# Reciprocal rows by one transpose, weight splits placed anew, and a reordered passage to the feed-forward part

## The diff under test

The reciprocals are widened on ScalarE to 32 equal columns per head, and one transpose takes the place of four small matmuls. The splits of Wq, Wk, Wv, Wo and of the first four W tiles change engine or place. One run of warm transposes goes. In the passage, the third output tile has another PSUM bank, some copies come before maxima and exponentials, and GpSimd's additions to x2 follow the u splits.

```diff
 # buffers and places
-WARM_X, WARM_ADA, WARM_PROJ = 58, 6, 14
+WARM_X, WARM_ADA = 58, 6
-    ps_o = [ps_x, ps_x, ps_pT[0], ps_x]
+    ps_o = [ps_x, ps_x, ps_s[3], ps_x]
-    WO_AT, WO_LOAD_AT = 26, 23
+    WO_AT, WO_LOAD_AT, POOL_WO_AT = 26, 23, 60
 # GpSimd
-            for kt in range(KT):
+            low_wk(0)
+            for kt in range(KT // 2, KT):
                 pool.wait_ge(wv_hi, kt + 1)
...
+                if 0 <= s - POOL_WO_AT < KT - 1:
+                    low_wo(s - POOL_WO_AT)
             for w in range(UNITS - C_LAG, FIRST_O):
                 low_context(w)
-            for kt in range(KT):
-                low_wo(kt)
+            low_wo(KT - 1)
             low_context(UNITS - 4)
             low_context(UNITS - 3)
-            low_w(0)
+            low_w(2)
+            low_w(3)
             low_context(UNITS - 2)
             low_context(UNITS - 1)
-            low_w(1)
-            low_w(2)
-            low_w(3)
-            pool.wait_ge(h_lo, NT)
             for t in range(NT):
                 pool.wait_ge(hn_done, t + 1)
+                pool.wait_ge(u_lo, 2 + 2 * t)
 # TensorE
-                for j in range(GH):
-                    tr = pe.matmul(rb_bank(w)[j * DH:(j + 1) * DH], rinv[:, w % 2, j:j + 1].to_broadcast([P, DH]), ident[:], start=True, stop=True)
-                    tr.then_inc(rb_turned, 1)
+                pe.transpose(rb_bank(w), rinv_wide[:, w % 2].rearrange("p j d -> p (j d)"), ident[:]).then_inc(rb_turned, 1)
...
                 elif t == 2:
-                    for half in range(2):
-                        pe.wait_ge(pT_out[half], STEPS)
+                    pe.wait_ge(max_done, STEPS)
...
-            keep_warm(WARM_PROJ)
             ada_product(2)
-            project_first(0)
             ada_turn(2)
+            project_first(1, 0)
             ada_product(3)
-            project_first(1)
+            project_first(0, 0)
             ada_turn(3)
-            project_first(2)
-            project_first(3)
+            for kt in range(1, KT):
+                project_first(0, kt)
+                project_first(1, kt)
 # VectorE
             modulation(0)
+            modulation(1)
             parts_own(0)
-            modulation(1)
-            low_wq(0)
-            low_wk(0)
+            low_first_wq()
+            modulation(2)
             parts_own(1)
-            modulation(2)
             parts_own(2)
             modulation(3)
             parts_own(3)
+            for kt in range(KT // 2):
+                low_wv(kt)
...
                 if g == HALVES - 1:
                     finish_context(w3)
+                    out_of(GH * w1 + 2 * half + 1, 1)
...
+                if g == HALVES - 2:
+                    low_w(0)
+                    low_w(1)
 # ScalarE
             ada_out(0)
+            ada_out(1)
+            high_wk(0)
             full_own(0)
-            ada_out(1)
             high_wq(0)
-            high_wk(0)
+            ada_out(2)
             full_own(1)
-            ada_out(2)
...
+            def widen(w):
+                act.wait_ge(rinv_done, w + 1)
+                wait_if(act, rb_turned, w - 1)
+                act.copy(rinv_wide[:, w % 2], rinv[:, w % 2, :].unsqueeze(2).to_broadcast([P, GH, DH])).then_inc(rinv_wide_done, 1)
...
                     exponential(GH * w0)
+                    if w1 is not None:
+                        widen(w1)
+                    if g == HALVES - 1:
+                        out_of(GH * w1 + 3)
                     exponential(GH * w0 + 1)
...
+                if g == HALVES - 2:
+                    split_w(0)
+                    split_w(1)
...
+            widen(UNITS - 1)
             root_h(0)
-            split_w(0)
+            split_w(2)
+            split_w(3)
```

More of the change, by code:

```diff
@@ L95, in build_program @@
         ("stats2", [P, NT, 6], F32), ("mom2", [P, NT, 2], F32), ("rstd2", [P, NT], F32),
-        ("negmax", [P, STEPS], F32), ("half_max", [P, GH], F32), ("rowsum", [P, 2, GH], F32), ("rinv", [P, 2, GH], F32),
+        ("negmax", [P, STEPS], F32), ("half_max", [P, GH], F32), ("rowsum", [P, 2, GH], F32), ("rinv", [P, 2, GH], F32), ("rinv_wide", [P, 2, GH, DH], F32),
         ("eps", [P, 1], F32), ("poison", [P, NT], F32), ("rbT", [P, P], F32), ("cn", [P, NCN, P], F32),
@@ L103, in build_program @@
     stats2, mom2, rstd2, silu, ada_row = (small[n] for n in ("stats2", "mom2", "rstd2", "silu", "ada_row"))
-    eps, negmax, half_max, rowsum, rinv, poison, rbT, cn = (small[n] for n in (
-        "eps", "negmax", "half_max", "rowsum", "rinv", "poison", "rbT", "cn"))
+    eps, negmax, half_max, rowsum, rinv, rinv_wide, poison, rbT, cn = (small[n] for n in (
+        "eps", "negmax", "half_max", "rowsum", "rinv", "rinv_wide", "poison", "rbT", "cn"))
     params, at = {}, 0
@@ L180, in build_program @@
     xT_ready, xfull_done, x_hi, x_lo = (sem(n) for n in ("xT_ready", "xfull_done", "x_hi", "x_lo"))
-    wv_hi, wv_lo, v_mm, v_done = (sem(n) for n in ("wv_hi", "wv_lo", "v_mm", "v_done"))
+    wv_hi, wv_lo, wv_late_lo, v_mm, v_done = (sem(n) for n in ("wv_hi", "wv_lo", "wv_late_lo", "v_mm", "v_done"))
     wq_scaled, wq_hi, wk_hi, wq_lo, wk_lo = (sem(n) for n in ("wq_scaled", "wq_hi", "wk_hi", "wq_lo", "wk_lo"))
@@ L188, in build_program @@
     pT_out = [sem(f"pT_out{h}") for h in range(2)]
-    rinv_done, rb_turned, rbT_out, pv_done, cn_done, c_hi, c_lo, poison_done = (sem(n) for n in (
-        "rinv_done", "rb_turned", "rbT_out", "pv_done", "cn_done", "c_hi", "c_lo", "poison_done"))
+    rinv_done, rinv_wide_done, rb_turned, rbT_out, pv_done, cn_done, c_hi, c_lo, poison_done = (sem(n) for n in (
+        "rinv_done", "rinv_wide_done", "rb_turned", "rbT_out", "pv_done", "cn_done", "c_hi", "c_lo", "poison_done"))
     wo_hi, wo_lo, o_mm, x2_done, ln2_step, mom2_done, std2_done, hn_done = (sem(n) for n in (
@@ L367, in low_w @@
                 pool.tensor_tensor(w_part[r][1][:], w_raw[r][:], w_part[r][0][:].bitcast(F32), ALU.subtract).then_inc(w_lo, 1)
-            for kt in range(KT):
+            low_wk(0)
+            for kt in range(KT // 2, KT):
                 pool.wait_ge(wv_hi, kt + 1)
-                pool.tensor_tensor(wv[1][:, kt], wv_raw[:, kt], wv[0][:, kt].bitcast(F32), ALU.subtract).then_inc(wv_lo, 1)
+                pool.tensor_tensor(wv[1][:, kt], wv_raw[:, kt], wv[0][:, kt].bitcast(F32), ALU.subtract).then_inc(wv_late_lo, 1)
             for s in range(STEPS):
@@ L424, in values_of @@
                 for kt in range(KT):
-                    if i == 0:
+                    if i == 0 and kt < KT // 2:
                         pe.wait_ge(wv_lo, kt + 1)
+                    elif i == 0:
+                        pe.wait_ge(wv_late_lo, kt + 1 - KT // 2)
                     for x, y in SPLIT:
@@ L477, in turn_rb @@
             def turn_rb(w):
-                pe.wait_ge(rinv_done, w + 1)
+                pe.wait_ge(rinv_wide_done, w + 1)
                 if w == 0:
@@ L534, in turn_h @@
                 pe.wait_ge(max_done, STEPS)
+                if t == 3:
+                    pe.wait_ge(x2_done, 3)
                 for kt in range(KT):
@@ L557, in ada_turn, with project_first @@
                 mm.then_inc(ada_turned, 1)
[L559 to L569, removed]
+            def project_first(i, kt):
+                if kt == 0:
+                    pe.wait_ge(wk_lo if i else wq_lo, 1)
+                pe.wait_ge(x_lo, kt + 1)
+                for m, (x, y) in enumerate(SPLIT):
+                    mm = pe.matmul(proj_bank(i), wqk[x][:, i, kt, :], xT[0][y][:, kt, :], start=(kt == 0 and m == 0),
+                                   stop=(kt == KT - 1 and m == TERMS - 1))
+                if kt == KT - 1:
+                    mm.then_inc(proj_mm, 1)
             pe.wait_ge(ident_step, 3)
@@ L637, in hidden @@
                 if lo == 0 and f < len(ps_u):
-                    pe.wait_ge(*((pT_out[1], STEPS), (cn_done, UNITS), (x2_done, NT - 1), (x2_done, NT))[f])
+                    pe.wait_ge(*((pT_out[1], STEPS), (cn_done, UNITS), (pT_out[0], STEPS), (x2_done, NT))[f])
                 pe.wait_ge(h_lo, hi)
@@ L764, in low_other, with low_first_wq, low_wv @@
                 dve.tensor_tensor(xT[1][1][:, kt, :], ps_s[kt][:], xT[1][0][:, kt, :].bitcast(F32), ALU.subtract).then_inc(x_lo, 1)
[L766 to L772, removed]
+            def low_first_wq():
+                dve.wait_ge(wq_hi, 1)
+                dve.scalar_tensor_tensor(out=wqk[1][:, 0], in0=wqk_raw[:, 0], scalar=SC, in1=wqk[0][:, 0].bitcast(F32),
+                                         op0=ALU.mult, op1=ALU.subtract).then_inc(wq_lo, 1)
+            def low_wv(kt):
+                dve.wait_ge(wv_hi, kt + 1)
+                dve.tensor_tensor(wv[1][:, kt], wv_raw[:, kt], wv[0][:, kt].bitcast(F32), ALU.subtract).then_inc(wv_lo, 1)
             def low_w(f):
@@ L854, in inverse @@
                 dve.wait_ge(exp_done, GH * (w + 1))
-                wait_if(dve, rb_turned, GH * (w - 1))
```

(20 more changed lines are left out.)

## The program it belongs to

```python
emb = silu(sin_emb(timestep)) @ W_ada + b_ada
scale, shift = split(emb[:, None, :], 2, axis=-1)
x = ln(src) * (1.0 + scale) + shift
q, k, v = heads(x @ Wq + bq), heads(x @ Wk + bk), heads(x @ Wv + bv)      # 16 heads of 32
scores = einsum('bhqd,bhkd->bhqk', q / sqrt(32), k) + attention_bias
scores = where(src_mask, -inf, scores)
ctx = merge(einsum('bhqk,bhkd->bhqd', softmax(scores), v))
x = x + (ctx @ Wo + bo)
h = ln(x) * g2 + beta2
u = h @ W1 + b1                                                         # 512 -> 2048
x = x + (u * sigmoid(1.702 * u)) @ W2 + b2
# then each group of four channels is turned by theta and phi
```

## Where the time went without the edit

| | before |
|---|---|
| time, median of 3 (lowest to highest) | 343.39 us (341.86 to 343.62) |
| profiled execution: time, span of its slowest core | 341.68 us, 339.9 us |
| busy share PE, DVE, ACT, POOL | 94%, 65%, 63%, 52% |
| PE waits in all, by the waits view | about 15 us |
| of it: output projection for GpSimd | 3.5 us |
| of it: scores for VectorE's maxima | 2.3 us |
| of it: transposes of h for VectorE | 2.1 us |
| of it: transposes of exponentials, for copies | 1.9 us |
| of it: second product for u, longest 1.1 us | 1.3 us |

### Profiler output for the unedited kernel

How to read it: one execution, slowest core, us unless ns; L and a number is a source line. 1 busy time by engine, 2 the same in 40 slices (tenths; PEclk the granted TensorE clock), 3 DMA queues, 4 the chain that set the end, 5 groups by cost and what they waited for, 6 DMA issues and landing times.

```text
span 339.9 us, 7677 instructions; the slowest of 8 cores (334.5 to 339.9 us)
## 1 busy us (share of the span) xinstructions
PE 318.2 (94%) x2974; PEld 248.1 (73%) x2974; DVE 222.4 (65%) x543; ACT 215.0 (63%) x385; POOL 177.1 (52%) x113
## 2 busy tenths in 40 slices
PE   7898999899999999999999995999798999999993
PEld 7676877577677776777766674687697888888872
DVE  5656366668677886777888882553855557564557
ACT  3456784678777988778888993478443555445420
POOL 1006899989797899988986678033650000000000
PEclk9999999999999999999999999899999999999998
DMA  6999920775657876566777961302500332320003
GB/s 177 335 344 350 354 83 0 193 203 184 220 161 235 232 213 223 193 188 209 211 222 196 323 196 41 97 2 65 173 14 14 111 123 68 118 64 0 0 2 123
DMA packets 15444, 53.21 MB, mean 157 GB/s; under 512 B 1968, under 2 KB 1968, under 8 KB 15280
## 3 DMA queue, kind: packets, MB, share of 16 engines
q1 hardware_dynamic: 15408, 52.72, 49.8%
HBM read 51.67 MB, written 1.05 MB: 155 GB/s over the span
## 4 chain that ended last, share of the span: by engine, by line
PE 74%; DVE 8%; DMA 6%; POOL 4%; issue 4%; ACT 3%; SPq 0%; DVEq 0%; ACTq 0%
PE ps_pT L474 15%; PE ps_s L651 10%; PE ps_ctx L503 7%; PE ps_x L418 7%; PE ps_s L462 7%; PE ps_pT L642 6%; DMA row<-in_bias 3%; PE ps_x L642 3%; PE ps_ctx L642 3%; PE ps_x L428 2%; DMA xin<-in_x 2%; PE ps_x L528 2%; PE ps_pT L428 2%; PE ps_ctx L428 2%; POOL wv L371 2%
## 5 line engine op out<-in xcount | busy, mean ns | idle before, releaser
L377 POOL TENSOR_TENSOR row<-row,maskneg 128x1024 f32<-128x1024 f32 x64 | 136.7, 2151 | 24.5 <-DMA row<-in_bias 19.3
L1094 ACT ACTIVATE row<-row,negmax 128x1024 f32<-128x1024 f32 x64 | 73.5, 1149 | 3.4 <-DVE negmax L850 2.7
L474 PE MATMUL ps_pT<-ident,row 128*128 128x128 f32 x512 | 71.5, 280 | 2.0 <-ACT probT L687 1.3
L474 PEld LDWEIGHTS ps_pT<-ident,row 128*128 128x128 f32 x512 | 54.7, 141 | 19.1 <-issue 14.3
L687 ACT COPY probT<-ps_pT 128x512 f32<-128x512 f32 x80 | 45.1, 585 | 29.9 <-PE ps_pT L474 28.7
L850 DVE CUSTOM_DVE_ANT_0 row<-ps_s,row,half_max 128x512 f32<-128x512 f32 x64 | 44.9, 740 | 20.8 <-PE ps_s L462 20.8
L651 PE MATMUL ps_s<-w_part,u 128*128 128x512 f32 x192 | 46.3, 391 | 1.3 <-DVE u L977 1.3
L846 DVE CUSTOM_DVE_ANT_0 row<-ps_s,row 128x512 f32<-128x512 f32 x64 | 41.4, 685 | 7.3 <-PE ps_s L462 7.3
L651 PEld LDWEIGHTS ps_s<-w_part,u 128*128 128x128 f32 x192 | 35.8, 188 | 9.3 <-DVE u L977 1.9
L503 PE MATMUL ps_ctx<-probT,vst 128*32 128x128 f32 x1024 | 34.4, 275 | 0.3 <-ACT rbT L1105 0.2
L687 DVE COPY probT<-ps_pT 128x512 f32<-128x512 f32 x48 | 33.0, 687 | 1.4 <-PE ps_pT L474 0.7
(11 more groups left out here) (157 smaller groups left out, 418.9 us busy)
## 6 DMA issues: line engine op xcount, KB each, us to landing
row<-in_bias SPq DMA_DIRECT2D x64, 512.0 KB, 4.4
w_raw<-in_W SPq DMA_DIRECT2D x16, 512.0 KB, 4.2
xin<-in_x SPq DMA_DIRECT2D x4, 512.0 KB, 11.4
ada<-in_W_ada SPq DMA_DIRECT2D x4, 512.0 KB, 9.8
wqk_raw<-in_wqk SPq DMA_DIRECT2D x4, 512.0 KB, 7.5
wv_raw<-in_Wv SPq DMA_DIRECT2D x1, 1024.0 KB, 14.6
wo_raw<-in_Wo SPq DMA_DIRECT2D x4, 256.0 KB, 9.4
out<-out_sb SPq DMA_DIRECT2D x4, 256.0 KB, 2.1
```

Of the source, the lines that this page charges most:

```text
L377: pool.tensor_tensor(row[s % RING][:], row[s % RING][:], maskneg[:, un % NT, :], ALU.add).then_inc(mask_added, 1)
L474: tr = pe.transpose(ps_pT[half][:, m * P:(m + 1) * P], row[s % RING][:, kt * P:(kt + 1) * P], ident[:])
L1094: act.activation(row[s % RING][:], row[s % RING][:], ACT.Exp, scale=-1.0, bias=negmax[:, s:s + 1], accum_out=rowsum[:, un % 2, j:j + 1]).t ...
```

## Measured

New time over old: 0.9727, so faster.

The changed kernel takes 333.12 us (median of 4 runs, 332.17 to 336.13) against 342.62 us of the kernel before in the same comparison (4 runs, 341.37 to 343.62). The ratio is 0.9727, with a 95% interval of 0.9684 to 0.977: 9.4 us less by the ratio, where 11.5 us were forecast. The profiled execution took 333.92 us, with spans of 327.1 to 332.1 us on its cores.

What follows compares the result with a forecast made beforehand. TensorE, 94% busy, was taken to set the pace, so only removed TensorE work or ended waits count. The pieces sum to 12.8 us, less about 1.3 us for new waits: 11.5 us, giving 331.9 us, range 328.0 to 336.5 us.

Steps and rivals of the forecast that it cites:

- TensorE's waits: Over the whole kernel before: TensorE is 94% busy and its waits come to about 15 us.
- The Wo splits: Before the output projection: splits moved between mask additions end TensorE's 3.53 us stall and the lowered clock after it; 5.1 us.
- three splits would fall into time in which GpSimd waits for bias rows: Between the mask additions: three of the four Wo splits fill GpSimd's idle time; part of the 5.1 us piece.
- The start: Fourteen warm transposes go, and Wv splits are shared with VectorE so the first values product stops waiting for each; 2 us.
- The W splits on GpSimd and the normalised tile: Earlier W splits free the normalised tile (2.69 us beside them) and cut the 2.1 us wait of h's transposes; 2 us.
- The additions to x2: GpSimd's residual additions leave the first u splits alone; 1 us.
- The reciprocal rows: One transpose for four matmuls saves 0.22 us in each of 15 units, 3.3 us; 2 us after ScalarE's costs.
- The rival: Widening copy before ScalarE's second exponential holds TensorE 1 us in each of 15 units; near 346 us; slower had chance 0.02.
- The smaller waits around the last copies: Around the last copies: ending smaller waits gives 0.7 us.
- the 1.3 us set aside for new waits: Over the whole kernel: new waits take back about 1.3 us of the 12.8 us sum.

## Afterwards

### Why the prediction was right

The direction, the size within a fifth and the range were right. The gain is a sum of small pieces on TensorE's path, and its two largest are the start and the new places of the first W splits together with the later additions to x2. With the start undone alone the kernel lost 4.0 of its 9.4 us by the time and 2.5 us by its stages; with those splits and additions undone alone it lost 3.7 us by the time. The account of the core means, from stages: 2.8 us at the start, 2.1 us in the attention, 1.0 us ahead of the output projection, 2.8 us in the passage behind it, 1.0 us before the second product; 0.7 us were lost at the end of the attention. TensorE's waits, put at about 15 us in all, come to 16.3 us when the rows of the waits view are added up; no term of the sum hangs on that.

**The Wo splits, forecast as the largest piece (5.1 us), were worth nothing that the time shows.** With them undone alone the kernel took 333.15 us, a ratio of 0.9716 where the changed kernel has 0.9727, with an uncertainty of some 3 us. The stage from the input's transposes to the product had a mean of 1.43 us then, 1.31 us in the changed kernel, so most of the 1.0 us ahead of the output projection is not theirs either. The step that failed was that three splits would fall into time in which GpSimd waits for bias rows. On all eight cores of the changed kernel the last two additions start without a wait, and each 1.3 us split moves them back: on core 0 the last addition ends 2.5 us after the scores of half-unit 30 began; with the splits late it ends 2.2 us ahead of them. The 3.53 us stall was read on the slowest core of one execution; the eight cores of the kernel before lay between none and 3.7 us, and the later a core's last addition ended, from 2.4 us ahead of those scores to 2.5 us behind them, the longer its stall. What the early splits do is cut the extremes: with them the distance from the input's transposes to the product, 0.92 us without a stall, was at most 2.3 us over the cores of five kernels, with late splits 3.6 to 4.6 us at worst in each of three, and there the slowed product came on top (4.57 to 4.59 us instead of 2.95 us). That should help the slowest core at times; no run here settles by how much.

**The start** was forecast at 2 us and undersized. Without the waits for the Wv splits the first two values products took 5.5 us instead of 6.9 us, which is the 1.5 us on every core. The shorter way to that product gave a mean of 1.3 us; this stage differs by core and execution, with means of 14.6 to 15.9 us in the six kernels with the new start and of 16.8 and 17.1 us in the two with the old one.

**The W splits on GpSimd and the normalised tile**, forecast at 2 us, gave 2.6 us: with the splits and the additions put back the least passage went from 29.1 to 31.7 us and the tile from 0.55 to 2.67 us, ending 0.3 us behind GpSimd's splits, and TensorE waited 2.39 us for it. The Trainium skill, "SBUF — State Buffer", section "SBUF: two separate sides", says that VectorE and GpSimd share a port pair: when VectorE's instruction runs in a mode that uses two ports, or has two inputs in SBUF, whichever of the two engines starts first holds the pair for its whole instruction and the other is blocked. The trace agrees in that the tile ends only behind the split; which mode the tile's instruction runs in, no trace shows.

**The additions to x2**, forecast at 1 us, gave 0.96 us on every core. They were undone only together with the splits, but the trace shows where it lies: VectorE's first split of u took 1.64 us beside them in the kernel before (core 7), and 0.69 us in the changed kernel (core 4), where they come later.

```profile
254.52 1.64 DVE L977 TENSOR_TENSOR u<-uf,u 128x512 fp32r<-128x512 f32 x1 [0.69 <-ACT u L1229]
...
247.80 0.69 DVE L983 TENSOR_TENSOR u<-uf,u 128x512 fp32r<-128x512 f32 x1 [0.69 <-ACT u L1250]
```

**The reciprocal rows**, forecast at 2 us net, gave 2.1 us in the attention, 2.3 us with the stages behind it; with four matmuls put back alone the time rose by 1.0 us, with an uncertainty that is larger. The rival, that the widening copy holds TensorE by 1 us a unit and brings the time to some 346 us (331.9 and 15 us are 346.9 us), did not come: the waits for the copied rows total 2.8 us in the changed kernel. Of these, 1.52 us stand once, in the last half-unit, and belong to its new order: they are there with four matmuls and no widening copy as well.

**The smaller waits around the last copies**, forecast at 0.7 us, came to about nothing. The new order of the last half-unit costs 0.6 us: the copy put ahead of the last maxima delays them, the last exponentials and, behind these, the copied reciprocal rows, for which TensorE then waits 1.52 instead of 0.23 us. With that order undone the passage was 28.5 us instead of 29.1 us. The other PSUM bank of the third output tile can be counted to the same term and was not undone alone; by the waits it ended one of 0.52 us for a copy out of the old bank, which stands on every core of the kernel before:

```profile
231.74 1.08 PE L520 MATMUL ps_pT<-identr,xT 128*128 128x128 f32 x8 [0.52 <-DVE probT L687]
```

So the 5.1 us of one piece that did not come were made up in part by pieces that came out larger and by the 1.3 us set aside for new waits, and the total fell 2.1 us short. That it fits so well is in part chance.

### What to carry to other kernels

Read a stall on all cores before pricing it: the wait that differed by core here was set by the arrival of a row, and removing such a wait moves the slowest core only when that core has it, while the gains that were equal on every core added up. Moving work ahead in an engine's order is free only where that engine idles at that very place; check the idle column of the instructions around it, on every core. Place GpSimd's long SBUF passes where VectorE has nothing urgent from SBUF to do: here a tile beside them took 2.67 us instead of 0.55 us, a split 1.64 us instead of 0.69 us.

### What was unexpected in the hardware

In the kernels with the single transpose, some cores stop in the middle of a context product, between two matmuls with no wait between them. Timeline of the changed kernel, core 4, and the granted clock there (us, PE busy, PEld busy, DVE, ACT and POOL busy, PEclk, DMA share, GB/s):

```profile
200.20 1.07 PE L503 MATMUL ps_ctx<-probT,vst 128*32 128x128 f32 x30 [0.47 <-ACT rbT L1120]
...
203.14 0.61 PE L503 MATMUL ps_ctx<-probT,vst 128*32 128x128 f32 x2 [1.86 <-issue]
...
203.68 1.97 PE L476 MATMUL ps_pT<-ident,row 128*128 128x128 f32 x8
```

```profile
203.50:207.00 3.50, 3.50 (x19) 3.32 (x18) 0.00 (x0) 1.90 (x3) 0.76 (x2) 0.56 0.32 69
```

After the stop the granted clock had a mean of 0.56, most of the stretch at the lower of its two levels (1.2 of 2.4 GHz), and the eight transposes took 1.97 us instead of 1.09 us (core 0); the stage cost this core 3.2 us more than core 0 (7.66 against 4.42 us), and it was the slowest. The stop comes after matmul 30 of 32, in the kernel with the start as before, which has fourteen more warm transposes, after matmul 16, so at one place of the instruction stream. It lasted from 0.16 to 2.96 us, on eight of the 40 cores that were profiled with the single transpose: two of the changed kernel, four with the start as before, one with the W splits and one with the Wo splits as before. It came on none of the 24 cores that were profiled with four matmuls per unit. On core 4 the trace has a 16 KB transfer of instructions that begins at 200.9 us, on core 0, which did not stop, at 197.2 us. The Trainium skill, "Runtime: NRT & Kernel Launch", section "Instruction fetch mechanics", has the engines fetch code in blocks of 16 KiB by DMA and calls the cost mostly hidden; the traces agree with blocks of that size, but on these eight cores the cost was not hidden. A block that comes late fits the traces of all 40 cores: the eight that stopped went on 1.30 to 1.62 us after the end of their last 16 KB transfer, and none of the others came to that place earlier than 1.36 us after it. What makes the block late, and whether the weights' transfers have a part in it, was not tried.
